# Network two of a two-network graph kernel: statistics of the undivided context, one operation for the low half of the features, and transposes ahead of the linear layer

## The diff under test

Network two no longer divides the context by the softmax sum s. With c the undivided context, (c/s - mean(c/s)) / (std(c/s) + eps) equals (c - mean(c)) / (std(c) + eps * s). So the sum plus 1e-10 is multiplied by eps on VectorE, the statistics are taken straight from PSUM, the factor D / (D - 1) moves under the root as a constant of the operation that adds eps times s, and ScalarE's normalisation reads PSUM. Two ScalarE operations, one VectorE operation for each graph (the reciprocal) and one for each step (the variance's factor) go. The low half of the features of second layers, which VectorE (two thirds) and GpSimd (one third) made, is made by VectorE alone. TensorE does the transposes of step k+2 ahead of the linear layer of step k+1's graph 0. ScalarE's `x_normalise` moves ahead of `factor_high(it, k + 1, 1)`.

```diff
...
@@ -950,8 +946,6 @@
                     low_high_pass(pe, ps_wh[:, n % 2, m, :], pairs)
                     if m == 0:
                         pe.wait_ge(hT_lo_ready, after(it, k, 1, 1))
-                        if layer == 1:
-                            pe.wait_ge(hT_rest_ready, after_group(it, group_of(k), 1, 1))
                     last = high_low_pass(pe, ps_wh[:, n % 2, m, :], pairs)
                 last.then_inc(wh_psum, 1)
 
...
@@ -997,9 +991,9 @@
                 if not last:
                     for ht in range(1, KT):
                         factor(it, k + 1, ht)
-                    linear(it, k + 1, 0)
                     if not last_two:
                         transpose_o(it, k + 2)
+                    linear(it, k + 1, 0)
                     scores(it, k + 1)
 
             transpose_adj(0).then_inc(oT_psum, 1)
...
@@ -1035,7 +1029,7 @@
                 s, done = k % STREAMS, (o_ready if k % STEPS < STREAMS else res_o_ready)
                 act.wait_ge(c_shift_ready, after(it, k, 1, 1))
                 for b in range(G):
-                    last = act.activation(ctx_o[s][:, b, :], ctx_o[s][:, b, :], ACT.Identity,
+                    last = act.activation(ctx_o[s][:, b, :], ps_ctx[:, b, 0:D], ACT.Identity,
                                           bias=c_shift[:, b:b + 1], scale=c_rstd[:, b:b + 1])
                 last.then_inc(done, 1)
 
...
@@ -1074,12 +1068,6 @@
                 act.wait_ge(lin_out, after(it, k, G, 1 + b + 1))
                 act.activation(lin_hi[:, b, 0:D], lin[:, b, :], ACT.Copy).then_inc(lin_hi_ready, 1)
 
-            def divide(it, k, b):
-
-                act.wait_ge(inv_den_ready, after(it, k, G, b + 1))
-                act.activation(ctx_o[k % STREAMS][:, b, :], ps_ctx[:, b, 0:D], ACT.Copy,
-                               scale=inv_den[:, b:b + 1]).then_inc(ctx_done, 1)
-
             def step(it, k, final=False):
                 last, last_two = final and k == 3, final and k >= 2
                 act.wait_ge(uT_ready, after(it, k, 1, 1))
...
@@ -1089,12 +1077,10 @@
                 linear_high(it, k, 1)
                 if not last:
                     factor_high(it, k + 1, 0)
-                for b in range(G):
-                    divide(it, k, b)
+                if k in (2, 3) and not final:
+                    x_normalise(it, k)
                 if not last:
                     factor_high(it, k + 1, 1)
-                if k in (2, 3) and not final:
-                    x_normalise(it, k)
                 c_normalise(it, k)
                 if not last:
                     factor_high(it, k + 1, 2)
...
@@ -1141,20 +1127,13 @@
                 pool.tensor_tensor(lin_lo[:, 0, 0:D], lin[:, 0, :], lin_hi[:, 0, 0:D].bitcast(F32),
                                    ALU.subtract).then_inc(lin_lo_ready[0], 1)
 
-            def hT_low_rest(it, k):
-
-                pool.wait_ge(hT_ready, after_group(it, group_of(k), 1, 1))
-                pool.wait_ge(hT_hi_ready, after(it, k, 1, 1))
-                pool.tensor_tensor(hT_lo[k % STREAMS][:, KT - 1], hT[:, KT - 1],
-                                   hT_hi[k % STREAMS][:, KT - 1].bitcast(F32), ALU.subtract).then_inc(hT_rest_ready, 1)
-
             def x_power(it, s):
                 pool.wait_ge(x_var_ready, after_group(it, s, 1, 1))
                 pool.tensor_tensor(x_rstd[s % STREAMS][:], x_var[:], minus_half[:], ALU.pow).then_inc(x_rstd_ready, 1)
 
             def sigma(it, k):
-                pool.wait_ge(c_var_ready, after(it, k, 1, 1))
-                pool.tensor_tensor(c_sigma[:], c_var[:], half[:], ALU.pow).then_inc(c_sigma_ready, 1)
+                pool.wait_ge(c_mv_done, after(it, k, G, G))
+                pool.tensor_tensor(c_sigma[:], c_mv[:, :, 1], half[:], ALU.pow).then_inc(c_sigma_ready, 1)
 
             def res_scale(it, k):
 
...
@@ -1179,8 +1158,6 @@
                 if k in (2, 3):
                     res_scale(it, k)
                     res_shift(it, k)
-                if (k + 2) % STEPS >= STREAMS and not final or k == 1:
-                    hT_low_rest(it, k + 2)
                 if not (final and k == 3):
                     linear_low(it, k + 1)
 
...
@@ -1249,28 +1226,24 @@
                     mask = const[:, C_LEFT + m, :].unsqueeze(1).to_broadcast([P, G, S])
                     dve.tensor_tensor(sides[t][:, :, m, :], a[:], mask, ALU.mult).then_inc(sides_done, 1)
 
-            def inverse_sum(it, k, b):
-                dve.wait_ge(ctx_psum, after(it, k, G, b + 1))
-                dve.tensor_scalar(den[:, b:b + 1], ps_ctx[:, b, ONE:ONE + 1], SUM_EPS, None,
-                                  ALU.add).then_inc(den_done, 1)
-                dve.wait_ge(den_done, after(it, k, G, b + 1))
-                dve.reciprocal(inv_den[:, b:b + 1], den[:, b:b + 1]).then_inc(inv_den_ready, 1)
-
             def context_stats(it, k):
-                s = k % STREAMS
-                for b in range(G):
-                    dve.wait_ge(ctx_done, after(it, k, G, b + 1))
-                    dve.bn_stats(c_stats[:, b, :], ctx_o[s][:, b, :]).then_inc(c_stats_done, 1)
+
+
+                for b in range(G):
+                    dve.wait_ge(ctx_psum, after(it, k, G, b + 1))
+                    dve.bn_stats(c_stats[:, b, :], ps_ctx[:, b, 0:D]).then_inc(c_stats_done, 1)
+                    dve.tensor_scalar(eps_den[:, b:b + 1], ps_ctx[:, b, ONE:ONE + 1], SUM_EPS, SIGMA_EPS,
+                                      ALU.add, ALU.mult).then_inc(eps_den_done, 1)
                 carried_wait(c_stats_done, after(it, k, G, G))
                 for b in range(G):
                     dve.bn_aggr(c_mv[:, b, :], c_stats[:, b, :]).then_inc(c_mv_done, 1)
-                dve.wait_ge(c_mv_done, after(it, k, G, G))
-                dve.tensor_scalar(c_var[:], c_mv[:, :, 1], D / (D - 1.0), None, ALU.mult).then_inc(c_var_ready, 1)
 
             def context_shift(it, k):
 
+                dve.wait_ge(eps_den_done, after(it, k, G, G))
                 dve.wait_ge(c_sigma_ready, after(it, k, 1, 1))
-                dve.tensor_scalar(c_sigma_eps[:], c_sigma[:], SIGMA_EPS, None, ALU.add).then_inc(c_sigma_eps_done, 1)
+                dve.scalar_tensor_tensor(out=c_sigma_eps[:], in0=c_sigma[:], scalar=(D / (D - 1.0)) ** 0.5,
+                                         in1=eps_den[:], op0=ALU.mult, op1=ALU.add).then_inc(c_sigma_eps_done, 1)
                 dve.wait_ge(c_sigma_eps_done, after(it, k, 1, 1))
                 dve.reciprocal(c_rstd[:], c_sigma_eps[:]).then_inc(c_rstd_done, 1)
                 dve.wait_ge(c_rstd_done, after(it, k, 1, 1))
...
@@ -1294,7 +1267,7 @@
                                                     op0=ALU.max, op1=ALU.subtract)
                 else:
                     dve.wait_ge(hT_ready, after_group(it, group_of(k), 1, 1))
-                    last = dve.tensor_tensor(lo[:, 0:KT - 1], hT[:, 0:KT - 1], hi[:, 0:KT - 1], ALU.subtract)
+                    last = dve.tensor_tensor(lo, hT[:], hi, ALU.subtract)
                 last.then_inc(hT_lo_ready, 1)
 
             def linear_bias(it, k, b):
...
@@ -1341,8 +1314,6 @@
                 linear_bias(it, k, 1)
                 exp_low(it, k)
                 linear_low(it, k)
-                for b in range(G):
-                    inverse_sum(it, k, b)
                 if not last:
                     factor_low(it, k + 1, 0)
                 context_stats(it, k)
```

More of the change, by code:

```diff
@@ L807, in network_two @@
         dT_lo = sb("dT_lo", [P, G, S], F32R)
-        den = sb("den", [P, G])
-        inv_den = sb("inv_den", [P, G])
+        eps_den = sb("eps_den", [P, G])
         c_stats = sb("c_stats", [P, G, 6])
         c_mv = sb("c_mv", [P, G, 2])
-        c_var = sb("c_var", [P, G])
         c_sigma = sb("c_sigma", [P, G])
@@ L838, in network_two @@
         o_ready, oT_psum, hT_ready = sem("o_ready"), sem("oT_psum"), sem("hT_ready")
-        hT_rest_ready = sem("hT_rest_ready")
         hT_hi_ready, hT_lo_ready = sem("hT_hi_ready"), sem("hT_lo_ready")
@@ L848, in network_two @@
         dT_hi_ready, dT_lo_ready = sem("dT_hi_ready"), sem("dT_lo_ready")
-        ctx_psum, den_done, inv_den_ready = sem("ctx_psum"), sem("den_done"), sem("inv_den_ready")
-        ctx_done, c_stats_done, c_mv_done = sem("ctx_done"), sem("c_stats_done"), sem("c_mv_done")
-        c_var_ready, c_sigma_ready = sem("c_var_ready"), sem("c_sigma_ready")
+        ctx_psum, eps_den_done = sem("ctx_psum"), sem("eps_den_done")
+        c_stats_done, c_mv_done, c_sigma_ready = sem("c_stats_done"), sem("c_mv_done"), sem("c_sigma_ready")
         c_sigma_eps_done, c_rstd_done = sem("c_sigma_eps_done"), sem("c_rstd_done")
```

## The program it belongs to

```python
h = jnp.maximum(_layernorm(x), 0.0)
for l in range(2):
    u_left  = einsum('bih,bjh->bij', h, h @ W_left[l].T) / temper
    u_right = einsum('bih,bjh->bij', h, h @ W_right[l].T) / temper
    u = u_left * (upper with diagonal) + u_right * adj_tri.T
    delta = exp(u) * adj
    attention = delta / (sum(delta, axis=2) + 1e-10)
    ctx = attention @ (h @ W_lin[l].T + b_lin[l])
    mu, sigma = mean(ctx), std(ctx, ddof=1)
    h = relu((ctx - mu) / (sigma + 0.001) * ln_a[l] + ln_b[l])
x = x + h
```

## Baseline

| | |
|---|---|
| median of 3 runs | 1938.52 us |
| span of the profiled execution | 1936.0 us |
| TensorE matmul busy, whole span | 1797.3 us (93%) |
| VectorE, ScalarE, GpSimd busy | 1571.7, 1043.1, 803.2 us |
| TensorE matmul busy in 1200 to 1800 us, inside network two | 585.78 of 600 us, granted clock 1.00 |
| VectorE, ScalarE, GpSimd busy there | 464.34, 361.95, 186.42 us |

### Its profile

How to read it: one execution, slowest core, us unless ns; L and a number is a source line. 1 busy time by engine, 2 the same in 40 slices (tenths; PEclk the granted TensorE clock), 3 DMA queues, 4 the chain that set the end, 5 groups by cost and what they waited for, 6 DMA issues and landing times. The chain is left out here.

```text
span 1936.0 us, 37396 instructions
## 1 busy us (share of the span) xinstructions
PE 1797.3 (93%) x11840; PEld 1733.0 (90%) x11840; DVE 1571.7 (81%) x4163; ACT 1043.1 (54%) x2030; POOL 803.2 (41%) x819
## 2 busy tenths in 40 slices
PE   6999999999998999999879999999999999999996
PEld 6988888888988889888879999999999999999996
DVE  6888888888888888888877777777777777777775
ACT  5454454444545444544546566655666566566654
POOL 4544554445544555445562333323233332323333
PEclk9999999999999999999989999999999999999998
DMA  5001110011100110101211110011111001111100
GB/s 167 15 30 35 38 35 14 27 38 35 32 19 27 38 35 14 38 27 38 71 47 36 38 38 27 19 35 33 38 38 38 18 28 30 38 38 38 38 9 25
DMA packets 55991, 68.79 MB, mean 36 GB/s; under 512 B 3616, under 2 KB 54304, under 8 KB 55968
## 3 DMA queue, kind: packets, MB, share of 16 engines
q1 hardware_dynamic: 55968, 68.51, 11.1%
HBM read 43.33 MB, written 25.17 MB: 35 GB/s over the span
## 5 line engine op out<-in xcount | busy, mean ns | idle before, releaser
L509 POOL TENSOR_TENSOR n_proj_lo<-n_proj,n_proj_hi 128x384 fp32r<-128x384 f32 x256 | 264.3, 1053 | 297.8 <-ACT n_proj_hi L444 297.8
L67 PE MATMUL n_ps_w<-n_w_hi,hT_halves 128*128 128x384 f32 x1152 | 272.5, 344 | 0.2 <-DVE n_proj L687 0.2
L72 PE MATMUL n_ps_w<-n_w_hi,hT_halves 128*128 128x384 f32 x1152 | 262.7, 335 | 0.0
L77 PE MATMUL n_ps_w<-n_w_lo,hT_halves 128*128 128x384 f32 x1152 | 262.6, 335 | 0.0
L72 PEld LDWEIGHTS n_ps_w<-n_w_hi,hT_halves 128*128 128x128 f32 x1152 | 206.8, 188 | 0.0
L77 PEld LDWEIGHTS n_ps_w<-n_w_lo,hT_halves 128*128 128x128 f32 x1152 | 205.6, 188 | 0.0
L1157 POOL TENSOR_TENSOR n_c_sigma<-n_c_var,n_half 128x2 f32<-128x2 f32 x64 | 44.4, 694 | 378.2 <-DVE n_c_var L1268 378.2
L67 PEld LDWEIGHTS n_ps_w<-n_w_hi,hT_halves 128*128 128x128 f32 x1152 | 194.9, 189 | 0.5 <-DVE n_proj L687 0.5
L444 ACT ACTIVATE n_proj_hi<-n_proj 128x384 fp32r<-128x384 f32 x256 | 126.1, 517 | 88.8 <-DVE n_proj L687 88.1
L412 ACT ACTIVATE ctx_o<-ctx_o,n_c_shift,n_c_rstd 128x384 f32<-128x384 f32 x128 | 83.8, 702 | 162.6 <-DVE n_c_shift L581 162.6
L1314 DVE TENSOR_TENSOR n_wh_lo<-n_ps_wh,n_wh_hi 128x512 fp32r<-128x512 f32 x192 | 132.9, 692 | 44.6 <-ACT n_wh_hi L1071 44.6
(11 more groups left out here) (148 smaller groups left out, 5100.2 us busy)
## 6 DMA issues: line engine op xcount, KB each, us to landing
x_in<-x SPq DMA_DIRECT2D x64, 384.0 KB, 3.4
x<-x_out SPq DMA_DIRECT2D x32, 384.0 KB, 2.7
out<-x_out SPq DMA_DIRECT2D x32, 384.0 KB, 2.5
adj_in<-adj SPq DMA_DIRECT2D x64, 128.0 KB, 2.9
n_w_raw<-weights SPq DMA_DIRECT2D x12, 576.0 KB, 6.8
row<-rows SPq DMA_DIRECT2D x12, 192.0 KB, 5.6
const<-consts SPq DMA_DIRECT2D x1, 320.0 KB, 3.6
col<-columns SPq DMA_DIRECT2D x1, 6.0 KB, 7.8
```

Source lines behind the costliest of these rows:

```text
L67: pe.matmul(out, a_hi, b_hi, start=(i == 0), stop=False)
L72: pe.matmul(out, a_lo, b_hi, start=False, stop=False)
L77: last = pe.matmul(out, a_hi, b_lo, start=False, stop=(i == len(pairs) - 1))
L509: pool.tensor_tensor(proj_lo[:, b, m], proj[:, b, m], proj_hi[:, b, m].bitcast(F32), ALU.subtract).then_inc(proj_lo_ready, 1)
```

## Forecast, written ahead of the run

TensorE was taken to bound network two; plus 35 us of waiting for the context minus 20 us of feature wait, with the shorter normalisation, made some plus 13 to 15 us: 1952 us, between 1934 and 1964.

## Measured

The kernel now needs 0.58% more time.

The changed kernel takes 1950.5 us (median of 4 runs, 1946.28 to 1951.32) against 1938.11 us before (1936.72 to 1939.93): ratio 1.0058, 95% interval 1.0044 to 1.0072. That is 12.4 us slower; 1952 us was forecast.

The account below looks back on a forecast made before the run.

Parts of the forecast that it names:

- the old wait: In network two, TensorE's wait for the low half of the second-layer features: 14.2 us in 22 waits, 0.65 us each.
- the new wait: TensorE's transposes, put ahead of the linear layer, would wait for this step's normalised context: 32 to 38 us in all.
- two terms of the sum: Plus 35 us for transposes waiting on the context, minus 20 us for the features' low half no longer awaited.
- TensorE bounds network two, and the work taken from VectorE and ScalarE lies off its path.: TensorE is busy 585.78 of 600 us; removed division, reciprocals and variance factor gain only if a TensorE wait ends sooner.
- In the 32 steps that transpose their own context, TensorE would stand for 1.0 to 1.2 us.: Transposes would stand at 1431.73 us, the context's end at perhaps 1432.75 us: 32 to 38 us in all.
- The context is late because its shift is queued on VectorE behind the low half of factor tile 1: That low half follows TensorE's own work, so removing earlier operations leaves the normalisation's shift near 1431.6 us.
- the rival: Shift and normalisation come over half a microsecond sooner, as the shorter chain relieves factor tile 1: 1928 us; faster 0.18.
- The low half of the features, as one operation without GpSimd's share beside it: On VectorE, 958 ns against 1503: about 0.55 us sooner, with earlier transposes leaving nearly none of TensorE's 0.65 us wait.
- The removal of the old wait: TensorE no longer waiting for the second-layer features' low half in 32 of network two's 64 steps: minus 18 to 21 us.
- Reading PSUM would bring the normalisation to about 582 ns per graph.: ScalarE's context normalisation, reading PSUM at about 582 ns each, may end at 1432.75 us.

## Afterwards

### Why the prediction was right

The kernel became 12.4 us slower (1950.5 against 1938.11 us; 1952 was forecast). Main cause: the transposes now stand where TensorE is ready for them 1.0 us before the normalised context exists, in 32 steps; that costs more than the old wait of 0.65 us, which the same reordering removes. The kernel before with that reordering alone took 1950.69 us, and the changed kernel with the reordering alone undone took 1937.01 us. The direction and the new wait were foreseen rightly; one step of the reasoning was wrong, and the closeness of 1952 to 1950.5 is in part luck, as two terms of the sum were too small by nearly the same amount.

- *TensorE bounds network two, and the work taken from VectorE and ScalarE lies off its path.* Right. VectorE's busy time fell by 53 us and ScalarE's by 77 us, and with all of it removed but the old order kept the kernel stood at 1937.01 us beside a kernel before of 1937.04.
- *In the 32 steps that transpose their own context, TensorE would stand for 1.0 to 1.2 us.* Right: 0.99 us on the matmul row, 1.2 us on the weight loads (25.1 us in 21 waits).
- *The context is late because its shift is queued on VectorE behind the low half of factor tile 1, so the shorter chain ahead of it gains nothing.* Right, and shown. The shorter chain brought sigma forward, from 0.98 us before the end of TensorE's last factor matmul (1430.91 and 1431.89 us) to 2.18 us before it (1436.47 and 1438.65 us), but it was taken up only at 1437.77, and the shift ended 0.33 us before that matmul's end in both kernels. So the rival, that the shift would come half a microsecond sooner and bring the kernel to 1928 us, did not come true. With the shift moved ahead of that low half, nothing else changed, the changed kernel took 1919.44 us, 31.1 us less, and the wait fell to 0.15 us.
- *The low half of the features, as one operation without GpSimd's share beside it, would take 958 ns for 1503 and so, with the earlier transposes, remove TensorE's wait of 0.65 us.* The wait did go, but this step of the reasoning was wrong. GpSimd's share was over at 1437.33 us, before VectorE's operation began at 1437.53. In the kernel before, the single operation alone took 1777 ns and the kernel 1937.82 us, no change. With the new order alone and the work still shared, the operation took 686 ns and the wait was gone. What stretched it was GpSimd's subtraction for the linear layer; with that left out in these steps, and the old order, the operation took 952 ns and the kernel 1909.33 us. The new order helps because the transposes, and with them GpSimd's subtraction, come earlier, so that it is over when VectorE begins. The 958 ns had been read from the operation of the first layers, which takes one input from PSUM, and it was not alone: in the kernel before it took 0.96 us in the midst of a GpSimd operation. On this the Trainium skill, page "SBUF — State Buffer", section "Who interferes with whom", says that a VectorE instruction with two SBUF inputs and a GpSimd one that reads SBUF exclude each other, the second to issue waiting for the whole of the first. By that rule, as an estimate, VectorE's operation would end after GpSimd's by the time that its own elements take; the traces agree, with 0.55 us for 512 elements and 0.82 us for 768, at a pace of 1.04 ns for each element between the undisturbed 686 and 952 ns.
- *Sizes.* The removal of the old wait was put at 18 to 21 us. Removed by leaving out GpSimd's subtraction it was worth 27.1 us, since the weight loads had waited 0.85 us where the matmul row showed 0.65. By difference the new wait then cost 12.4 + 27.1 = 39.5 us, 1.2 us in each of 32 steps, where the sum took 35. The two errors nearly cancelled, and that was luck: 12.4 us, against 13 to 15 forecast.
- *Reading PSUM would bring the normalisation to about 582 ns per graph.* Mis-sized: it took 668 ns, from 701, which moved the context by 0.07 us for the pair. The 582 ns belonged to another operation, a copy with a scale and no bias. The new order with the old division took as long (1950.69 us) as the whole change.

### What to carry to other kernels

When a consumer is moved forward on the engine that bounds the kernel, read from the timeline when its input is complete, and what stands ahead of the input's last producer in that producer's queue; shortening the chain does nothing while its last operations are queued behind something that follows the bounding engine. Here the same change with two lines exchanged on VectorE went from 1950.5 to 1919.44 us, and it needed both: the new order and the exchange with the old, longer chain left TensorE's wait for the context at 1.0 us, and that kernel took 1956.76 us, with a new wait of 1.09 us in 16 steps besides. A slow operation should be checked against what runs beside it before its size or its split is blamed, and compared only with one that reads its inputs from the same memories.

### What the runs showed of the hardware

- VectorE's subtraction with both inputs in SBUF took 952 ns for 128x768 with no GpSimd operation beside it and 1777 ns behind a GpSimd subtraction; 128x512 took 686 ns and, behind one, 1503 ns. Masks of 128x256 went from 0.42 to 1.24 us behind one. An operation of 128x768 with one input in PSUM took 0.96 us behind a GpSimd operation that was under way. For the undisturbed ones the Trainium skill, page "VectorE: DVE Perf Modes", section "The TRN2 errata — SBUF-src ops pay a fixed extra latency per instruction", gives (N + 151) / 0.96 ns for an fp32 `tensor_tensor` addition, 691 ns at 512 elements. By it 768 would be 957 ns, an estimate; the traces agree within 1%, with 686 and 952 ns.
- The idle time on the matmul row was smaller than that on the weight-load row for the same wait (0.65 and 0.85 us; 0.99 and 1.2 us), and the change in total time followed the larger (27.1 us for 32 waits, 0.85 us each).
- Which of the two engines started first went with the loss, in the masks too, where no run tested it by itself. Masks that began 0.54 us ahead of GpSimd's operation took 0.42 us each; with GpSimd's 0.06 us ahead (1427.30 and 1427.36 us) VectorE lost 1.6 us in the two, and TensorE waited 1.1 us. With GpSimd's 0.14 us ahead, in the kernel of 1919.44 us, the masks took 1.23 us each as well, and TensorE waited 0.24 us.
